# Two mixture-of-experts routing stages: work moved between stages, counts in bfloat16, a shared expert woven into the listing

## What was changed

Five things change. In the embedding, the addition of `b_o` that fills `H` goes from GpSimd to VectorE (`keep_rows`). In the first route, the experts' shares (`weight`) are no longer computed; the same instructions run at the start of VectorE's part of the linear attention (`shares`). The table of experts by block goes from the middle of `dve_tables` to the end of `dve_list`, behind the last one-hot matrices. The counts take `chosen`, `ones` and the triangle `before` as bfloat16 (in both routes). The last two batches of the shared expert are named between groups of the listing. In the second route the choice of the expert is no longer made for all tokens at once, but batch by batch in the linear attention (`choose`).

```diff
+            def keep_rows(b, s):
+                dve.wait_ge(x_ready, b + 1)
+                dve.tensor_tensor(H[:, bass.ds(b * TT, TT), :], xg[:, s], b_o.unsqueeze(1).to_broadcast((P, TT, D)), ALU.add).then_inc(x_kept, 1)
             def step(b, s, last):
                 if not last:
                     add_positions(b + 1, 1 - s)
+                keep_rows(b, s)
...
-                self.chosen = te()
+                self.chosen = take(NT * E, BF16).rearrange("p (t e) -> p t e", e=E)
...
-                wide = self.wide[:, 0:N * E].rearrange("p (n e) -> p n e", e=E)
-                link(dve.tensor_tensor(wide, self.start.unsqueeze(1).to_broadcast((P, N, E)),
-                                       count[:, 0:N].unsqueeze(2).to_broadcast((P, N, E)), ALU.is_le))
-                link(dve.tensor_reduce(self.expert, wide, AX.X, ALU.add))
-                link(dve.tensor_scalar(self.expert, self.expert, -1.0, None, ALU.add))
-                link(dve.tensor_copy(self.experti, self.expert))
...
             # in dve_list, behind the loop over the groups
+                if end is not None:
+                    return
+                link(dve.tensor_tensor(wide, self.start.unsqueeze(1).to_broadcast((P, N, E)),
+                                       count[:, 0:N].unsqueeze(2).to_broadcast((P, N, E)), ALU.is_le))
+                link(dve.tensor_reduce(self.expert, wide, AX.X, ALU.add))
+                link(dve.tensor_scalar(self.expert, self.expert, -1.0, None, ALU.add))
+                link(dve.tensor_copy(self.experti, self.expert))
                 dve.wait_ge(self.listed, NT // G)
...
-                    pe.matmul(ps[:, self.within + h, :], before, flat[:, h * 512:(h + 1) * 512], start=True, stop=True)
+                    pe.matmul(ps[:, self.within + h, :], beforeb, flat[:, h * 512:(h + 1) * 512], start=True, stop=True)
...
             # pe_route5
-            for b in range(B):
-                if b + 1 < B:
-                    gate_up(b + 1)
+            for b in range(B - 2):
+                gate_up(b + 1, 0)
                 if b == 3:
-                    pe.wait_ge(lists_ready, 3)
+                    pe.wait_ge(lists_ready, 4)
                     d5.pe_count(pe, chosen5, 1)
+                gate_up(b + 1, 1)
                 down(b)
-            d5.pe_list(pe)
+            d5.pe_list(pe, 0, 2)
+            gate_up(B - 1, 0)
+            d5.pe_list(pe, 2, 3)
+            gate_up(B - 1, 1)
+            d5.pe_list(pe, 3, 4)
+            down(B - 2)
+            d5.pe_list(pe, 4, 6)
+            down(B - 1)
+            d5.pe_list(pe, 6)
...
             # act_route5
-            for b in range(B):
-                silu(b)
-            d5.act(act)
+            for b in range(B - 1):
+                silu(b, 0)
+                silu(b, 1)
+            d5.act(act, 0, 2)
+            silu(B - 1, 0)
+            d5.act(act, 2, 3)
+            silu(B - 1, 1)
+            d5.act(act, 3)
...
             # dve_route5 (the shares, L1718 to L1727, are taken out here)
             gated(4)
+            d5.dve_tables(dve)
             residual_5(3)
-            d5.dve_tables(dve)
             gated(5)
+            d5.dve_slots(dve)
             residual_5(4)
-            d5.dve_slots(dve)
+            d5.dve_list(dve, 0, 1)
             gated(6)
+            d5.dve_list(dve, 1, 3)
             residual_5(5)
+            d5.dve_list(dve, 3, 4)
             gated(7)
+            d5.dve_list(dve, 4, 6)
             residual_5(6)
-            d5.dve_list(dve)
+            d5.dve_list(dve, 6)
             residual_5(7)
...
         def dve_linear(dve):
             dve.sem_inc(added, 2 * K5 * TT)
+            shares(dve)
...
+            def choose(b):
+                tiles = bass.ds(b * TT, TT)
+                shape = (P, TT, E10)
+                dve.wait_ge(lg10_read, b + 1)
+                dve.tensor_reduce(best[:, tiles], d10.logits[:, tiles, :], AX.X, ALU.max).then_inc(choice_steps, 1)
+                dve.wait_ge(choice_steps, b * 4 + 1)
+                dve.tensor_tensor(weighed, d10.logits[:, tiles, :], best[:, tiles].unsqueeze(2).to_broadcast(shape), ALU.is_equal).then_inc(choice_steps, 1)
...
+                dve.tensor_tensor(d10.chosen[:, tiles, :], rev.unsqueeze(1).to_broadcast(shape), best[:, tiles].unsqueeze(2).to_broadcast(shape),
+                                  ALU.is_equal).then_inc(chosen10, 1)
             def step(b, s, ahead, behind):
...
                 if ahead >= 2:
                     f9.dve_norm(dve, b + 2, s, lambda: dve.wait_ge(f9.turned, b + 1))
+                if behind >= 1:
+                    choose(b - 1)
...
             top_logits(B - 1)
+            choose(B - 1)
...
         def dve_route10(dve):
-            link(dve.tensor_reduce(best, d10.logits, AX.X, ALU.max))
-            link(dve.tensor_tensor(wide, d10.logits, best.unsqueeze(2).to_broadcast((P, NT, E10)), ALU.is_equal))
-            link(dve.tensor_scalar(rev, count[:, 0:E10], -1.0, float(E10), ALU.mult, ALU.add))
-            link(dve.tensor_tensor(wide, wide, rev.unsqueeze(1).to_broadcast((P, NT, E10)), ALU.mult))
-            link(dve.tensor_reduce(best, wide, AX.X, ALU.max))
-            dve.tensor_tensor(d10.chosen, rev.unsqueeze(1).to_broadcast((P, NT, E10)), best.unsqueeze(2).to_broadcast((P, NT, E10)),
-                              ALU.is_equal).then_inc(chosen10, 1)
             d10.dve_tables(dve)
             d10.dve_slots(dve)
             d10.dve_list(dve)
```

More of the change, by code:

```diff
@@ L129, in build @@
         before = take(P)
-        ones = take(P)
+        ones = take(P, BF16)
+        beforeb = take(P, BF16)
         row_of = take(1)
@@ L222, in pool_embed @@
                         ).then_inc(gathered[s * TT + t], 16)
-                    pool.wait_ge(x_ready, pair * 2 + s + 1)
-                    pool.tensor_tensor(H[:, bass.ds((pair * 2 + s) * TT, TT), :], xg[:, s],
-                                       b_o.unsqueeze(1).to_broadcast((P, TT, D)), ALU.add).then_inc(x_kept, 1)
         def dve_embed(dve):
@@ L1374, in __init__ @@
                 self.start = take(E)
+                self.first = take(E)
                 self.slot = take(NT * K).rearrange("p (t k) -> p t k", k=K)
@@ L1425, in dve_tables @@
                 link(dve.tensor_tensor(self.start, self.start, self.nblk, ALU.subtract))
-                wide = self.wide[:, 0:N * E].rearrange("p (n e) -> p n e", e=E)
-                link(dve.tensor_tensor(wide, self.start.unsqueeze(1).to_broadcast((P, N, E)),
-                                       count[:, 0:N].unsqueeze(2).to_broadcast((P, N, E)), ALU.is_le))
-                link(dve.tensor_reduce(self.expert, wide, AX.X, ALU.add))
-                link(dve.tensor_scalar(self.expert, self.expert, -1.0, None, ALU.add))
-                link(dve.tensor_copy(self.experti, self.expert))
                 link(dve.tensor_tensor(self.run, self.run, self.total, ALU.subtract))
-                link(dve.tensor_scalar(self.start, self.start, float(P), None, ALU.mult))
-                link(dve.tensor_tensor(self.run, self.run, self.start.unsqueeze(2).to_broadcast((P, E, NT)), ALU.add))
+                link(dve.tensor_scalar(self.first, self.start, float(P), None, ALU.mult))
+                link(dve.tensor_tensor(self.run, self.run, self.first.unsqueeze(2).to_broadcast((P, E, NT)), ALU.add))
                 half = 512 // E
@@ L1455, in dve_slots, with dve_list @@
                 link(dve.scalar_tensor_tensor(out=self.lo, in0=self.hi, scalar=-float(P), in1=self.slot, op0=ALU.mult, op1=ALU.add))
-            def dve_list(self, dve):
+            def dve_list(self, dve, first=0, end=None):
                 K, N, G = self.K, self.N, self.G
                 link = lambda ins: self.link(dve, ins)
-                for q in range(NT // G):
+                for q in range(first, NT // G if end is None else end):
                     s, tiles = q % 4, slice(q * G, (q + 1) * G)
@@ L1468, in dve_list @@
                                       self.hi[:, tiles, :].unsqueeze(3).to_broadcast((P, G, K, N)), ALU.is_equal).then_inc(self.hot_ready, 1)
+                if end is not None:
+                    return
+                E = self.E
+                wide = self.wide[:, 0:N * E].rearrange("p (n e) -> p n e", e=E)
+                link(dve.tensor_tensor(wide, self.start.unsqueeze(1).to_broadcast((P, N, E)),
[3 more added lines that the diff above has]
+                link(dve.tensor_copy(self.experti, self.expert))
                 dve.wait_ge(self.listed, NT // G)
@@ L1473, in dve_list, with act @@
                 dve.tensor_copy(self.tokens, self.tokf).then_inc(self.table, 1)
-            def act(self, act):
+            def act(self, act, first=0, end=None):
                 K, N, G = self.K, self.N, self.G
-                for q in range(NT // G):
+                for q in range(first, NT // G if end is None else end):
                     s = q % 4
@@ L1497, in pe_count, with pe_list @@
```

(97 more changed lines are left out.)

## The program it belongs to

```python
x = emb[tokens] + pos_enc(S, D)[None, :, :]
...                                   # attention; x + attn_out + out_proj_b
def _route(x2d, router_weight, e_bias):            # E, K = (16, 4), SCALE = 2.5
    scores = jax.nn.sigmoid(x2d @ router_weight.T)
    sc = scores + e_bias[None, :]
    ...                               # masked: the two best of four groups
    _, tidx = jax.lax.top_k(masked, K)
    tw = jnp.take_along_axis(scores, tidx, axis=1)
    tw = tw / (jnp.sum(tw, axis=-1, keepdims=True) + 1e-20)
    tw = tw * SCALE
    return (tidx, tw)
routed = jnp.einsum('te,teh->th', combine, yo)     # combine holds tw at tidx
shared = _mlp(hidden_states, sh_gate_w, sh_up_w, sh_down_w)
...                                   # linear attention
logits = x_flat @ router_w.T + router_b            # E = 32
routed_idx = jnp.argmax(logits, axis=-1)
out_flat = y_all[routed_idx, jnp.arange(n)]
```

## The kernel as it stood

| what | value |
|---|---|
| time, median of 3 runs | 1894.21 us (1893.02 to 1897.15) |
| the profiled execution: time, span | 1892.55 us, 1890.5 us |
| busy over the span: TensorE, VectorE, ScalarE, GpSimd | 83%, 69%, 49%, 29% |
| first route, 1057 to 1194 us: TensorE, VectorE, ScalarE busy | 112.17, 116.25, 52.75 us |
| linear attention, 1490 to 1690 us: TensorE, VectorE, ScalarE busy | 182.81, 152.05, 95.51 us |
| second route, 1691 to 1739 us: TensorE, VectorE, ScalarE busy | 10.92, 33.32, 10.18 us |
| embedding: add of one batch on VectorE (L249), on GpSimd (L225) | 1.23 us, 2.35 to 2.65 us |
| embedding: subtraction on VectorE (L258), alone, beside L225 | 0.69 us, 2.08 us |
| VectorE without work before the first row of the linear attention (L1900) | 10.76 us |

### Profiler output for the unedited kernel

How to read it: one execution, slowest core, us unless ns; L and a number is a source line. 1 busy time by engine, 2 the same in 40 slices (tenths; PEclk the granted TensorE clock), 3 DMA queues, 4 the chain that set the end, 5 groups by cost and what they waited for, 6 DMA issues and landing times. The chain is left out here.

```text
span 1890.5 us, 27425 instructions
## 1 busy us (share of the span) xinstructions
PE 1575.3 (83%) x7934; PEld 973.4 (51%) x7935; DVE 1297.3 (69%) x2558; ACT 927.1 (49%) x1722; POOL 553.0 (29%) x589
## 2 busy tenths in 40 slices
PE   5859999999997899999976797799992799962980
PEld 3432333333333456666654454699992577751760
DVE  3748888888883158888888598466664688755332
ACT  3644777777775266666653216333330455512430
POOL 5520000000000113333222000566655777001736
PEclk9987999999998999999996798899996899975995
DMA  3532223222211000000001600355564343021685
GB/s 107 173 136 72 62 73 96 92 60 59 61 35 33 1 1 1 23 23 23 23 23 45 244 1 0 104 171 171 166 151 136 100 121 118 23 85 43 189 152 178
DMA packets 103666, 159.47 MB, mean 84 GB/s; under 512 B 17485, under 2 KB 82125, under 8 KB 102861
## 3 DMA queue, kind: packets, MB, share of 16 engines
q1 hardware_dynamic: 83214, 101.96, 15.9%
q0 software_dynamic: 19200, 52.45, 11.5%
q10 hardware_dynamic: 1152, 3.81, 0.6%
HBM read 101.15 MB, written 56.62 MB: 83 GB/s over the span
## 5 line engine op out<-in xcount | busy, mean ns | idle before, releaser
L639 DVE TENSOR_REDUCE arena<-ps 128x1 f32<-128x512 f32 x512 | 323.0, 684 | 56.3 <-PE ps L431 52.9
L589 ACT ACTIVATE arena<-ps 128x512 f32<-128x512 f32 x512 | 291.4, 599 | 95.8 <-PE ps L457 85.4
L1547 POOL DMA_INDIRECT arena<-z_dram,arena x208 | 200.4, 963 | 237.3 <-DVEq L93 136.2
L457 PE MATMUL ps<-arena 99*128 99x512 bf16 x512 | 194.8, 385 | 3.7 <-DMA arena<-arena 3.6
L431 PE MATMUL ps<-arena 96*128 96x512 bf16 x512 | 181.6, 396 | 16.6 <-DMA arena<-split_dram 16.6
L1798 PE MATMUL ps<-arena 128*128 128x128 f32 x1152 | 142.0, 276 | 0.0
L1888 POOL DMA_INDIRECT arena<-y_dram,arena x128 | 126.9, 991 | 44.1 <-issue 37.6
L467 PE MATMUL ps<-arena 128*32 128x512 f32 x1024 | 136.4, 605 | 1.0 <-ACT arena L589 0.5
L1798 PEld LDWEIGHTS ps<-arena 128*128 128x128 f32 x1152 | 136.0, 193 | 0.1
L1006 PE MATMUL ps<-arena 128*128 128x256 f32 x512 | 115.4, 383 | 13.3 <-ACT arena L1105 13.3
L993 PE MATMUL ps<-arena 128*128 128x512 f32 x256 | 117.2, 612 | 9.9 <-ACT arena L1105 6.8
(11 more groups left out here) (262 smaller groups left out, 3094.5 us busy)
## 6 DMA issues: line engine op xcount, KB each, us to landing
y_dram<-arena SPq DMA_DIRECT2D x104, 256.0 KB, 2.2
arena<-split_dram SPq DMA_DIRECT2D x384, 64.0 KB, 2.3
split_dram<-arena SPq DMA_DIRECT2D x8, 1536.0 KB, 5.4
z_dram<-arena SPq DMA_DIRECT2D x16, 512.0 KB, 3.0
zT_dram<-arena SPq DMA_DIRECT2D x8, 512.0 KB
arena<-zT_dram SPq DMA_DIRECT2D x8, 512.0 KB, 7.2
arena<-in_w_gu SPq DMA_DIRECT2D x1, 4096.0 KB, 19.6
out<-arena SPq DMA_DIRECT2D x16, 256.0 KB, 2.4
```

Source lines behind the costliest of these rows:

```text
L457: pe.matmul(ps[:, 3 + i % 3, :], k6[0:QROWS, r, h, kt * P:(kt + 1) * P], q6[0:QROWS, r, h, :], start=True, stop=True).then_inc(s2_done, 1)
L589: act.activation(pT[:, kt % 2, h, :], ps[:, 3 + (g * 16 + c) % 3, :], ACT.Exp).then_inc(exp_done, 1)
L639: dve.tensor_reduce(nmax[:, qt, h:h + 1], ps[:, i % 3, :], AX.X, ALU.max, negate=True).then_inc(max_done, 1)
L1547: pool.indirect_dma_start(out=self.x[:, s, n, :], out_offset=None, in_=self.source, in_offset=bass.IndirectOffsetOnAxis(ap=self.d.tokens[: ...
```

## Expected

The prediction took VectorE's chain to bound both route stages, with added work paid only where no VectorE wait hides it. Terms 10 + 15 - 2.5 gave about 22 us less: 1872 us, within 1864 to 1881.

## On the chip

New time over old: 0.9885, so faster.

The changed kernel takes 1872.91 us, median of 4 runs (1871.79 to 1873.42), against 1894.05 us before: ratio 0.9885, 95% interval 0.9868 to 0.9902, so 21 us less.

A forecast was written before the change was run, and what follows sets the result against it.

The forecast's parts named there:

- three of its terms: First route about 10 us less, embedding even, linear attention some 2.5 us more.
- largest term: Second route: choice moved out, bfloat16 counts and expert table in a wait, about 15 us less.
- the first route, about 10 us predicted: First route: shares leave VectorE's order, table goes behind the last one-hot matrices, listing woven; about 10 us less.
- 9.0 us of shares: First route: the shares run 9.0 us in VectorE's unbroken order and leave it.
- stick out by some 2 us: First route: expert table fills VectorE's 4.96 us wait for the list; about 2 us of it sticks out.
- the embedding, even predicted: Embedding: some 3 us lost over the batches, some 3 us won by the earlier second gather; even.
- The 3 us won at the start: Embedding: the second gather starts earlier, some 3 us back.
- The loss of 0.4 us in each batch: Embedding: VectorE gains 1.23 us, loses the slow subtraction (2.08 against 0.69 us); 0.4 us a batch worse, some 3 us.
- 2.5 us predicted as 0.4 us in each step: Linear attention: 1.5 us of choosing per step ahead of a 1.13 us wait; 0.4 us shows, some 2.5 us in all.
- the shares fit into the 10.8 us without work at the start: Linear attention: shares fit VectorE's 10.76 us without work before the first gathered row, at no cost.

## Looking back

### Why the time came out as predicted, though three of its terms were mis-sized

The prediction was 1872 us, faster by 22 us, and the time was 1872.9 us. Its direction and its largest term were right; the three smaller terms were off, two of them against each other: the first route gave 4.1 us less than predicted, the embedding 3.6 us more. That the sum still came within 1 us of the measured time is luck.

**The main cause, sized rightly: the second route is a bare chain on VectorE.** The prediction took 15 us off it, by choosing batch by batch in the stage before, counting in bfloat16, and putting the table of experts into the wait for the list. The stage went from 47.35 to 32.56 us, 14.8 of the 19.8 us of span. With the choice alone put back it was 4.9 us longer; with the table and the counts put back, 8.5 us. The choice, the counts and the table took 5.0, 4.8 and 5.0 us less of the chain, which adds up to the whole: no other engine's work hid any of it. VectorE's wait ahead of the copy of the counts fell from 6.88 us with float32 products to 2.12 us with bfloat16 ones, at a granted clock of 0.55 and 0.50, so the clock is not the cause.

**Mis-sized: the first route, about 10 us predicted, 5.9 us measured.** The prediction took 9.0 us of shares off VectorE's order and, in sum, about 1 us off its waits. But the shares had covered waits for TensorE: without them VectorE waits 1.46 and 3.12 us for batch 4 of the shared expert and 1.24 us for batch 5, and with the last batches woven into the listing 3.00 and 5.36 us for batch 7. The waits of before, from batch 7 to the end of the list, were 6.14 + 4.96 = 11.1 us; after, the five waits are 14.2 us, 3.1 us more, and 9.0 - 3.1 = 5.9. With the shares alone put back the stage grew by 3.0 us, not 9.0; with the weaving alone undone by 2.6 us; with the table and the counts put back by 5.3 us. The three together are more than the 5.9 us of the whole: VectorE's work and TensorE's products stand side by side here, and shortening the one pays only as far as the other is shortened too. That the table of experts would stick out by some 2 us behind the finished list was near: 1.1 us.

**Mis-sized: the embedding, even predicted, 3.6 us gained.** The 3 us won at the start came as predicted: ScalarE takes over the second batch at 31.43 instead of 34.59 us. The loss of 0.4 us in each batch did not, and it doesn't follow from the two figures given for it (1.23 us of addition more, 1.39 us of subtraction less). From the second to the seventh batch that ScalarE takes over turned, a step is 13.12 or 13.13 us, against 12.84 to 13.10 us before, so 0.03 to 0.29 us a batch more; the quicker subtraction uncovers a wait of 0.46 us for ScalarE. With the addition alone put back on GpSimd a step was 12.97 to 13.19 us, so hardly any loss is left. And a gain was overlooked: before, the last batch came late (GpSimd waited 5.43 us from its last gather to the positions, 4.1 to 4.3 us in the batches ahead) and its step took 14.24 us; after, gathers run ahead of their use and it takes 13.13 us. With the addition put back on GpSimd the last step was 14.12 us again, and the stage 5.5 us longer, of which 1.9 us is more than the kernel of before had.

**Mis-sized, by place: the linear attention, 2.5 us predicted as 0.4 us in each step.** The steps cost nothing, 24.87 us before and 24.87 to 24.91 us after: VectorE passes 0.26 us of delay to TensorE, and two groups of products later 0.03 us of it is left (4.05 against 4.02 us from the turning of the next batch to its first value projection). What the choice costs lies at the end, where the choice of the last batch but one stands in the open: 1.4 us, seen when the choice alone was taken out (the last batch's stands in the second route). The prediction had the shares fit into the 10.8 us without work at the start. They fit, but not for nothing: GpSimd's copy of the row indices beside them took 0.63 instead of 0.21 us, and the first sums began their last row 0.8 us late; with the shares back in the first route the stage was 264.2 us, with them here it was 264.7 us in the profile with the weaving alone undone, 0.5 us more. Choice and shares together cost about 2 us.

**Not from the change, as far as the profiles show: 3 us more in the linear attention of the profiled execution.** It took 267.7 us after and 263.7 before. In four other profiles, three of which hold the same shares and choice, it took 264.2 to 264.9 us. The difference is TensorE's granted clock in the first 90 us of the stage. Windows of 20 us (length; busy us of TensorE, its weight loads, VectorE, ScalarE, GpSimd; granted clock; DMA), first before, then after, then with the shares back in the first route:

```profile
1455.20:1475.20 20.00, 12.52 (x34) 7.39 (x35) 13.24 (x38) 6.53 (x17) 15.21 (x17) 0.67 0.33 98
```

```profile
1445.20:1465.20 20.00, 11.66 (x28) 6.81 (x29) 13.42 (x39) 5.58 (x14) 15.10 (x16) 0.59 0.34 100
```

```profile
1447.10:1467.10 20.00, 12.45 (x35) 7.31 (x36) 13.27 (x38) 6.66 (x17) 15.29 (x17) 0.67 0.34 98
```

The first projections stay at the lower of the two levels, 1.2 GHz, for longer: the value projection of the first tile took 1.91 us after against 1.20 us before and 1.03 us with the shares back, where the clock had risen to 2.4 GHz earlier. Two more stretches follow in which the clock stays low for longer: the products of keys and values of the first batch took 3.65 us after and 2.78 us with the weaving alone undone, eight of the output projections 3.43 and 1.89 us. By VectorE's instructions, counted from the start of the stage, the changed kernel is 1.2, 2.1 and 3.2 us behind that other one after the three stretches, and 3.0 us at the end. The kernel of before has the third of them long, too (3.32 us), so 267.7 and 263.7 us differ by clock as well as by work. The kernel with the choice at once had the late rise too (1.91 us), the three others with shares the early one (1.03 us), so no edit was seen to set it. The Trainium skill, page "TensorE: Matmul & The Clock Gate", section "What's actually happening", says that the point of the rise varies from run to run; these profiles, one of each kernel, fit it with 1.03 to 1.91 us for one and the same product, but can't show it for one kernel. What decides it in one execution stayed open.

### What to carry to other kernels

Look first for stages in which one engine works alone, as the second route here: work that moves from there into another stage's waits, or into a wait behind it, comes off in full (4.9 us for the choice; about 5 us for the table, which is the 8.5 us of table and counts less 3.5 us of counts). In the busier stage it costs nothing where a wait takes it in, as in the steps of the linear attention, and its whole length where it stands in the open, 1.4 us at that stage's end. Where two engines alternate, list the waits that the removed work had covered before taking its whole length as gain: 9.0 us of removed work gave 3.0 us. A row gather that an engine queues behind its own arithmetic should be freed of it: here the second gather began 6.6 us earlier, and the second batch went on 3.2 us earlier.

### What the runs showed of the hardware that was not expected

In two places of this case an element-wise operation of VectorE and one of GpSimd stood side by side, and the shorter one was stretched. The subtraction that takes 0.69 us alone took 2.08 us beside GpSimd's addition, and GpSimd's copy of 16 indices in each partition took 0.63 us beside the shares and 0.21 us without them. The Trainium skill, page "SBUF — State Buffer", section "SBUF: two separate sides", says that a VectorE instruction with two inputs in SBUF and a GpSimd instruction that reads SBUF hold a common pair of ports in turn, each for a whole instruction; both pairs of numbers agree with it. The gather instructions of GpSimd beside the shares were mostly unmoved: 0.95 us, with single ones of 1.02 to 1.18 us (before, without the shares, a single one took 1.20 us). In the embedding the first gather of most batches, which begins beside VectorE's subtraction, takes 1.38 us now and took 0.99 us before.
